# Attention's scores in a ring of two PSUM slots, with the turns in two banks of their own

### What is the reference?

```python
qkv = xn @ w_qkv + b_qkv
qkv = qkv.reshape(B, N, 3, NH, HD).transpose(2, 0, 3, 1, 4)
q, k, v = (qkv[0], qkv[1], qkv[2])
q = _ln(q, g_q)
k = _ln(k, g_k)
attn = jax.nn.softmax(jnp.einsum('bhqd,bhkd->bhqk', q, k) * HD ** (-0.5), axis=-1)
o = jnp.einsum('bhqk,bhkd->bhqd', attn, v)
```

### Which lines change?

The scores keep two slots, banks 0 to 3: unit u uses slot u mod 2 and waits for the exponential of unit u - 2. Banks 4 and 5 are for turns alone. Each turn becomes two single-bank pieces: o after pairs 3 and 4, q and k of the first two heads after pairs 8 and 9, of the second two after pairs 10 and 11. TensorE's order within a pair becomes scores, weighing, scores, piece. VectorE reads and releases each piece by itself, and divides the output in halves. Before the first group and behind the last one the turns are pieces as well.

```diff
-T_AFTER = {7: 0, 9: 1}
-O_AFTER = 3
-def ring_units():
-    at, pairs = 0, []
-    for v in range(16):
-        units = [("S", 2 * v, at), ("S", 2 * v + 1, at + 1)]
-        at += 2
-        if v == O_AFTER:
-            units.append(("O", 0, at))
-            at += 1
-        if v in T_AFTER:
-            units.append(("T", T_AFTER[v], at))
-            at += 1
-        pairs.append(units)
-    return pairs, -(-at // 3) * 3
-RING_PAIRS, RING_LEN = ring_units()
-RING_AT = {p: (kind, n) for pair in RING_PAIRS for kind, n, p in pair}
+O_PIECES = {3: 0, 4: 1}
+T_PIECES = {8: (0, 0), 9: (0, 1), 10: (1, 0), 11: (1, 1)}
+CHAIN = 4
...
-                act.activation(prob[:, u % 8, :], ps[:, 2 * slot_of(u):2 * slot_of(u) + 2, :].rearrange("p a q -> p (a q)"),
+                act.activation(prob[:, u % 8, :], ps[:, 2 * (u % 2):2 * (u % 2) + 2, :].rearrange("p a q -> p (a q)"),
...
-            def bank(slot, a):
-                return ps[:, 2 * slot + a, :]
-            def turn_qk(g_next, h, slot):
+            def turn_qk(g_next, h, a, bank):
                 pe.wait_ge(split_ready, 4 * g_next + 4)
-                for a in range(2):
-                    to = bank(slot, a).bitcast(F16)
-                    for t in range(TILES):
-                        mm = pe.transpose(to[:, P128 * t:P128 * t + P128],
-                                          qk_split[:, t, a, 2 * h:2 * h + 2, :].rearrange("p e r -> p (e r)"), ident16[:, :])
+                to = ps[:, bank, :].bitcast(F16)
+                for t in range(TILES):
+                    mm = pe.transpose(to[:, P128 * t:P128 * t + P128],
+                                      qk_split[:, t, a, 2 * h:2 * h + 2, :].rearrange("p e r -> p (e r)"), ident16[:, :])
                 mm.then_inc(t_psum, 1)
...
-            def slot_free(g, p, before, after):
-                back = (p - 3) % RING_LEN
-                while back not in RING_AT or back < p and (
-                        RING_AT[back][0] == "O" and not before or RING_AT[back][0] == "T" and not after):
-                    back = (back - 3) % RING_LEN
-                kind, n = RING_AT[back]
-                of = g if back < p else g - 1
-                if kind == "S":
-                    wait(pe, exp_done, 32 * of + n + 1)
-                elif kind == "T":
-                    wait(pe, op_ready, HP * of + HP + n + 1)
-                else:
-                    wait(pe, o_ready, of)
-            def scores(g, u, par, slot):
+            def scores(g, u, par):
                 kt, a, h = u // 4, u // 2 % 2, u % 2
+                wait(pe, exp_done, 32 * g + u - 1)
                 if u < 2:
-                    pe.wait_ge(op_ready, HP * g + h + 1)
+                    pe.wait_ge(op_ready, 2 * HP * g + 2 * h + 2)
                 for e in range(2):
                     rows = slice(ROWS * e, ROWS * e + ROWS)
-                    mm = pe.matmul(bank(slot, e), qk_op[rows, 1 - par, 1, h, P128 * kt:P128 * kt + P128],
+                    mm = pe.matmul(ps[:, 2 * (u % 2) + e, :], qk_op[rows, 1 - par, 1, h, P128 * kt:P128 * kt + P128],
                                    qk_op[rows, 1 - par, 0, h, 512 * a:512 * a + 512], start=True, stop=True,
                                    tile_position=(ROWS * e, 0))
                 mm.then_inc(s_ready, 1)
...
-            def turn_o(g, slot):
-                pe.wait_ge(oacc_ready, 2 * g + 2)
-                for t in range(TILES):
-                    mm = pe.transpose(bank(slot, t // 4)[:, P128 * (t % 4):P128 * (t % 4) + P128], o_acc[:, P128 * t:P128 * t + P128],
+            def turn_o(g, i):
+                pe.wait_ge(oacc_ready, 2 * g + 1 + i)
+                for t in range(4 * i, 4 * i + 4):
+                    mm = pe.transpose(ps[:, CHAIN + i, P128 * (t % 4):P128 * (t % 4) + P128], o_acc[:, P128 * t:P128 * t + P128],
                                       ident[:, :])
                 mm.then_inc(oT_psum, 1)
             def group_b(g, par, before, after):
                 for v in range(16):
-                    for kind, n, p in RING_PAIRS[v]:
-                        if kind == "S":
-                            slot_free(g, p, before, after)
-                            if not before and n == 2:
-                                pe.wait_ge(qkn_ready, 2 * NT)
-                                pe.wait_ge(v_kept, NT)
-                            scores(g, n, par, p % 3)
-                        elif kind == "T" and after:
-                            slot_free(g, p, before, after)
-                            turn_qk(g + 1, n, p % 3)
-                        elif kind == "O" and before:
-                            slot_free(g, p, before, after)
-                            turn_o(g - 1, p % 3)
-                        if kind == "S" and n % 2 == 1:
-                            if v >= PV_LAG:
-                                weigh_v(g, v - PV_LAG, par)
-                            elif before:
-                                weigh_v(g - 1, 16 - PV_LAG + v, 1 - par)
+                    scores(g, 2 * v, par)
+                    if v >= PV_LAG:
+                        if not before and v == PV_LAG:
+                            pe.wait_ge(qkn_ready, 2 * NT)
+                            pe.wait_ge(v_kept, NT)
+                        weigh_v(g, v - PV_LAG, par)
+                    elif before:
+                        weigh_v(g - 1, 16 - PV_LAG + v, 1 - par)
+                    scores(g, 2 * v + 1, par)
+                    if before and v in O_PIECES:
+                        i = O_PIECES[v]
+                        wait(pe, op_ready, 2 * HP * g + 2 * HP - 1 + i)
+                        turn_o(g - 1, i)
+                    if after and v in T_PIECES:
+                        h, a = T_PIECES[v]
+                        if h == 0:
+                            wait(pe, o_ready, 2 * g - 1 + a)
+                        else:
+                            pe.wait_ge(op_ready, 2 * HP * g + 2 * HP + 1 + a)
+                        turn_qk(g + 1, h, a, CHAIN + a)
...
-            def read_operands(g, par, h, slot):
-                dve.wait_ge(t_psum, HP * g + h + 1)
-                dve.tensor_scalar(qk_op[:, 1 - par, 0, h, :], ps[:, 2 * slot, :].bitcast(F16), q_factor[:, :], None, ALU.mult)
-                ins = dve.tensor_copy(qk_op[:, 1 - par, 1, h, :], ps[:, 2 * slot + 1, :].bitcast(F16))
-                ins.then_inc(op_ready, 1)
+            def read_operands(g, par, h, a, bank):
+                dve.wait_ge(t_psum, 2 * HP * g + 2 * h + a + 1)
+                src = ps[:, bank, :].bitcast(F16)
+                if a == 0:
+                    dve.tensor_scalar(qk_op[:, 1 - par, 0, h, :], src, q_factor[:, :], None, ALU.mult).then_inc(op_ready, 1)
+                else:
+                    dve.tensor_copy(qk_op[:, 1 - par, 1, h, :], src).then_inc(op_ready, 1)
...
-            def divide_output(g, slot):
-                dve.wait_ge(oT_psum, g + 1)
-                src = ps[:, 2 * slot:2 * slot + 2, :].rearrange("p a (t h d) -> p (a t) h d", h=HG, d=32)
-                dve.reciprocal(den_inv[:, :, :].unsqueeze(3), src[:, :, :, HD:HD + 1]).then_inc(den_ready, 1)
-                dve.wait_ge(den_ready, g + 1)
-                dve.tensor_tensor(o_tok[:, bass.ds(g, 1), :, :].rearrange("p g t (h d) -> p (g t) h d", d=HD), src[:, :, :, 0:HD],
-                                  den_inv[:, :, :].unsqueeze(3).broadcast_to([P128, TILES, HG, HD]), ALU.mult).then_inc(o_ready, 1)
-            units = [(kind, n, p % 3) for pair in RING_PAIRS for kind, n, p in pair if kind != "S"]
+            def divide_output(g, i):
+                dve.wait_ge(oT_psum, 2 * g + 1 + i)
+                src = ps[:, CHAIN + i, :].rearrange("p (t h d) -> p t h d", h=HG, d=32)
+                half = slice(4 * i, 4 * i + 4)
+                dve.reciprocal(den_inv[:, half, :].unsqueeze(3), src[:, :, :, HD:HD + 1]).then_inc(den_ready, 1)
+                dve.wait_ge(den_ready, 2 * g + 1 + i)
+                dve.tensor_tensor(o_tok[:, bass.ds(g, 1), half, :].rearrange("p g t (h d) -> p (g t) h d", d=HD), src[:, :, :, 0:HD],
+                                  den_inv[:, half, :].unsqueeze(3).broadcast_to([P128, 4, HG, HD]), ALU.mult).then_inc(o_ready, 1)
             def group_b(g, par, before, after):
                 if before:
                     read_output(g - 1)
-                for kind, n, slot in units:
-                    if kind == "T" and after:
-                        if n == 0:
-                            split_qk(g + 1)
-                        read_operands(g + 1, 1 - par, n, slot)
-                    if kind == "O" and before:
-                        divide_output(g - 1, slot)
+                    for i in range(2):
+                        divide_output(g - 1, i)
+                if after:
+                    split_qk(g + 1)
+                    for h in range(HP):
+                        for a in range(2):
+                            read_operands(g + 1, 1 - par, h, a, CHAIN + a)
```

(69 more changed lines are left out.)

### What did one profiled run look like?

One profiled execution on the slowest core, in us unless ns is written; L12 is line 12 of the kernel. 1 busy time (PEld: TensorE's weight loads), 2 busy tenths in 40 slices (PEclk: granted clock), 3 DMA queues, 4 the chain that ended last, 5 costly groups with the idle time before them and its releaser, 6 DMA issues.

```text
span 629.2 us, 13140 instructions
## 1 busy us (share of the span) xinstructions
PE 563.8 (90%) x4532; PEld 295.9 (47%) x4532; DVE 330.4 (53%) x1124; ACT 375.1 (60%) x629; POOL 166.7 (26%) x321
## 2 busy tenths in 40 slices
PE   5999998589969799999999999999849999999997
PEld 3667776246536322222222222222127766776676
DVE  3788766337876513131313131316356778777785
ACT  1003100157646899999999999999833433444332
POOL 5435310236865200000000000010042443424330
PEclk9999999999999999999999999999988999999999
DMA  8839018000000000003000000200000000000000
GB/s 180 206 80 271 6 8 30 2 2 1 2 2 0 1 1 2 2 5 101 0 0 0 0 0 0 60 24 1 1 2 2 20 19 17 14 10 19 19 10 30
DMA packets 10759, 18.03 MB, mean 29 GB/s; under 512 B 2138, under 2 KB 8858, under 8 KB 10427
## 3 DMA queue, kind: packets, MB, share of 16 engines
q1 hardware_dynamic: 10714, 17.46, 12.6%
HBM read 14.44 MB, written 2.36 MB: 27 GB/s over the span
## 4 chain that ended last, share of the span: by engine, by line
PE 51%; ACT 18%; issue 13%; DVE 11%; POOL 4%; ACTq 1%; DVEq 0%; DMA 0%; SPq 0%; POOLq 0%
ACT arena L862 12%; PE ps L1213 10%; PE ps L1200 6%; PE ps L1326 4%; PE ps L957 3%; PE ps L943 3%; PE ps L1135 3%; PE ps L1146 2%; ACT arena L904 2%; PE ps L985 2%; PE ps L959 2%; DVE arena L1708 2%; PE ps L1118 2%; PE ps L1221 1%; ACT arena L892 1%
## 5 line engine op out<-in xcount | busy, mean ns | idle before, releaser
L862 ACT ACTIVATE arena<-ps 128x1024 f32<-128x1024 f32 x256 | 238.1, 1064 | 6.3 <-PE ps L1200 4.5
L1213 PE MATMUL ps<-arena,v_op 128*32 128x512 f32 x1024 | 136.2, 604 | 0.5 <-ACT arena L862 0.5
L1200 PE MATMUL ps<-arena 64*128 64x512 f16 x512 | 89.2, 384 | 16.0 <-ACT arena L862 10.4
L1200 PEld LDWEIGHTS ps<-arena 64*128 64x128 f16 x512 | 21.6, 93 | 128.1 <-ACT arena L862 91.5
L1326 PE MATMUL ps<-arena 128*128 128x256 f16 x432 | 59.3, 279 | 5.1 <-DVE arena L1704 5.1
L916 ACT ACTIVATE arena<-ps,b_sb 128x256 f32<-128x256 f32 x72 | 33.0, 468 | 51.5 <-PE ps L1327 51.5
L1575 DVE COPY o_acc<-ps 128x512 f32<-128x512 f32 x16 | 11.1, 692 | 97.2 <-PE ps L1213 97.2
L1337 PE MATMUL ps<-arena 128*128 128x288 f16 x288 | 56.7, 286 | 0.0
L654 POOL COPY v_op<-v_all 128x576 f32 (+1 forms) x8 | 5.4, 671 | 180.8 <-PE ps L1213 180.8
L1326 PEld LDWEIGHTS ps<-arena 128*128 128x128 f16 x432 | 41.1, 99 | 16.6 <-issue 6.2
L1135 PE MATMUL ps<-arena 128*128 128x288 f16 x192 | 45.9, 304 | 0.0
(11 more groups left out here) (223 smaller groups left out, 989.4 us busy)
## 6 DMA issues: line engine op xcount, KB each, us to landing
arena<-in_W_fold SPq DMA_DIRECT2D x1, 2304.0 KB, 17.8
x_sb<-in_x SPq DMA_DIRECT2D x2, 1152.0 KB, 14.8
out<-arena SPq DMA_DIRECT2D x16, 144.0 KB, 1.8
arena<-in_w_mod SPq DMA_DIRECT2D x1, 1944.0 KB, 11.1
qkn<-in_w SPq DMA_DIRECT2D x1, 1296.0 KB, 6.4
qkn<-in_x_t SPq DMA_DIRECT2D x1, 1152.0 KB, 7.5
v_all<-in_x_t SPq DMA_DIRECT2D x1, 1152.0 KB, 22.6
qkn<-in_w SPq DMA_DIRECT2D x1, 1152.0 KB, 5.8
```

The costliest lines, as they stand in the source:

```text
L862: act.activation(prob[:, u % 8, :], ps[:, 2 * slot_of(u):2 * slot_of(u) + 2, :].rearrange("p a q -> p (a q)"), ACT.Exp, scale=HD ** -0.5). ...
L1200: mm = pe.matmul(bank(slot, e), qk_op[rows, 1 - par, 1, h, P128 * kt:P128 * kt + P128], qk_op[rows, 1 - par, 0, h, 512 * a:512 * a + 512], ...
L1213: mm = pe.matmul(ps[32 * h:32 * h + 32, 6 + a, :], v_op[:, par, kt, h, :], prob[:, (2 * w + h // 2) % 8, 512 * (h % 2):512 * (h % 2) + 512 ...
```

### How long did it take before?

| | |
|---|---|
| time, median of 3 runs | 632.06 us (631.84 to 632.19) |
| profiled execution: time, span | 630.96 us, 629.2 us |
| TensorE busy, whole span | 563.8 us (90%) |
| ScalarE busy, whole span | 375.1 us (60%) |
| exponentials (L862), 256 in all | 238.1 us busy, 1064 ns each |
| ScalarE idle ahead of them | 6.3 us, 4.5 of it ended by scores (L1200) |
| 240 to 275 us: ScalarE, TensorE busy | 33.95, 33.30 us of 35.00 |
| 300 to 330 us: ScalarE, TensorE busy | 29.07, 28.44 us of 30.00 |
| turning o (L1221), 8 transposes in the chain of waits | 1.02 us |

### What was expected?

With two slots a loop through ScalarE and TensorE sets most pairs, TensorE those with a piece: 16 x 1.92 + 0.7 = 31.4 us a group against 30.0. Sum 632.1 + 11.4 - 1 = 642.5 us, 8 in 10 between 636 and 647.

### Did it help?

New time over old: 1.0148, so slower.

The changed kernel takes 641.7 us (640.1 to 642.09), the kernel before 632.02 beside it: a ratio of 1.0148, 95% interval 1.0131 to 1.0166. It is slower by 9.7 us, near the forecast 642.5 and inside its range. The profiled execution took 640.1 us with a span of 638.4.

A forecast was written before the change was run, and what follows sets the result against it.

The forecast's parts named there:

- a loop closes through both engines: Scores and exponentials in attention: with two slots, waits between TensorE and ScalarE make a pair 1.92 us instead of 1.83, 1.4 a group.
- a pair with a piece is TensorE's: 2.04 us: Pairs with half a turn: scores 0.54, weighing 1.00, piece 0.50, so 0.12 over 1.92, six times a group: 0.7 us.
- The base: Attention before the change: a group's 32 exponentials take 30.0 us, some 0.6 more than 16 pairs of 1.83.
- the loss that goes: Around the turns in attention: some 0.6 us a group, 0.51 in one gap, goes as turns leave the ring.
- The weighing between the scores: TensorE's order within a pair: weighing, 1.00 us, now lies in the loop of waits; the third slot had kept it out.
- The halves at the end: Output division in halves: VectorE's copy overlaps the turn and gives back about 1 us, by estimate.

### Why was the prediction right?

**The outcome and its cause.** The kernel became slower by 1.48% (641.7 against 632.02 us), as forecast, because the ring of scores has two slots in place of three. Two kernels show it that have the same order of scores and weighing and the same whole turns after the same pairs: with three slots, the turns in the ring, 630.9 us; with two slots, the turns in banks of their own, 642.6 us. The missing slot costs in two ways. In every pair a loop of waits through both engines takes longer than ScalarE's own pace, 1.88 us against 1.82. And the third slot had let ScalarE live on scores written earlier while TensorE turned q, k and o; without it most of what a turn takes beyond the slack of its pair stalls ScalarE, whether it comes whole (642.6 us) or in halves (641.7 us).

**Where in a group the time went.** A group of 4 heads takes 31.93 us against 30.67. ScalarE alone, with a start every 0.91 us, would need 32 x 0.91 = 29.1. Of the 2.8 us above that, the loop is 16 x (1.88 - 1.82) = 1.0 and the six pieces, in pairs of 2.19 us that are TensorE's own time without a wait, 6 x (2.19 - 1.88) = 1.9. The kernel before lost 30.67 - 29.1 = 1.6: by the starts of its even exponentials, 2.13, 2.13 and 2.46 us behind its three turns make 1.3, and 2.21 at the start of a group, whose reason was not tested, makes 0.4. So the change added 1.0 us by the loop and 1.9 - 1.3 = 0.6 at the turns, while the 0.4 at the start of a group is no longer lost on top: of the net 1.26 the loop is the larger part, though the pieces cost more by themselves. With seven of the eight transposes left out of each of the four q and k pieces a group took 30.64 us, 0.32 less a piece, and the kernel 634.2 us.

**At least half of the loss is where the pieces stand.** With the same six pieces apart, a pair without one between any two, the kernel took 635.6 us, 0.76% above the kernel before instead of 1.48%; a group took 31.01 us instead of 31.93. Without a piece TensorE needs 1.59 us for a pair, ScalarE 1.82; that difference pays back part of a piece, if the next piece doesn't follow at once. The prediction gave no weight to the places.

**The step "a loop closes through both engines".** It holds: exponential, scores, weighing, the odd scores and two more starts of exponentials bound two pairs. Its size was off: 1.92 us a pair were forecast, 1.88 to 1.89 came. Two terms had been read where they were long: an exponential lasts 1.02 us and not 1.07 when the one ahead of it is out of the way, and from the load of scores to their exponential it is 0.44 us and not 0.51 behind a weighing, when no second scores follow directly. One was too short: from the end of an exponential to the scores that waited for it, the trace has 0.05 us in the kernel before (327.543 to 327.594) and in the changed one, not 0.03. With these the loop is 1.02 + 0.05 + 0.32 + 1.00 + 0.44 + 0.91 = 3.74 us, 1.87 a pair. The kernel with one transpose in each piece of q and k shows the loop almost by itself; the loads of every second even unit's scores there stand 3.74 us apart:

```profile
320.65 0.10 PEld L1160 LDWEIGHTS ps<-arena 64*128 64x128 f16 x2 [0.17 <-ACT arena L843]
...
324.39 0.10 PEld L1160 LDWEIGHTS ps<-arena 64*128 64x128 f16 x2 [0.17 <-ACT arena L843]
...
328.13 0.10 PEld L1160 LDWEIGHTS ps<-arena 64*128 64x128 f16 x2 [0.50 <-ACT arena L843]
```

The loop thus costs 0.06 x 16 = 1.0 us a group, not the forecast 1.4.

**The step "a pair with a piece is TensorE's: 2.04 us".** Right that it is TensorE's, too small by 0.15. Two scores were priced 0.54 together and the piece at half a turn, 0.50. But a piece parts scores that would have stood side by side, so each takes 0.32, and a piece alone takes 0.55: 0.32 + 1.00 + 0.32 + 0.55 = 2.19. Against pairs of 1.88 that is 0.31 x 6 = 1.9 us a group, not 0.7.

On such changes of shape the Trainium skill, TensorEngine Tiling (Array Packing), Key Properties, says that "Changing tiling mode (not just tile) drains the TensorE". The rows agree in direction: scores (64 x 128), weighing (128 x 32) and transposes (128 x 128) are three shapes, and a piece cut in half took 0.55 us where half of the whole turn is 0.50. What TensorE does at such a switch is in no row.

**The base.** The prediction took 30.0 us for a group before, with 0.6 lost around the turns (30.0 - 16 x 1.83 is 0.7); but that was 32 exponentials in a window 30 us wide, and a group was 30.67, with about 1.6 lost. So 31.4 - 30.0 = 1.4 us of extra time a group was forecast, and 31.93 - 30.67 = 1.26 measured, while its three terms were off by 0.4 (the loop, too large), 1.2 (the pieces, too small) and 1.0 (the loss that goes, too small), and the errors nearly cancelled. The mechanism was right; that the total came within 1 us was in good part luck.

**The weighing between the scores.** The prediction said that it "lies in the loop; the third slot had kept it out". That holds: put between the scores in the kernel before, which has three slots, it gave 630.9 us against 632.5, slightly faster. Taken out from between them in the changed kernel, it gave 646.4, some 4 to 5 us slower, since weighing and piece then stand back to back and leave ScalarE 1.55 us without new scores. Its pairs away from the pieces were no faster either (1.83 and 2.00 us in turn, by the starts of the even exponentials). So with two slots the other order is no way out; between the scores is the better place.

**What TensorE lost, the page tells as a gap of ScalarE.** The wait that repeats in each pair with a piece (0.21 us, released by the scores) is on the engine that should be full. The Trainium skill, Perfetto Trace Analysis, Optimization Strategy, says of such consistent bubbles that they can mean too little SBUF or PSUM for the next tile. It agrees here: PSUM's two banks moved from the ring to the turns are worth 11.7 us.

**The halves at the end gave back 0.9 us that nothing used.** The prediction took 1 us off for them, an estimate without a row behind it. In the traces the last division of an output ends 4.28 us after the last exponential before the change and 3.38 after it. But TensorE's next transposes begin 3.3 us after the last exponential's end in both (453.91 to 457.19 us, 462.52 to 465.79), as their loads show, the kernel before first:

```profile
457.19 0.20 PEld L1292 LDWEIGHTS ps<-ident,arena 128*128 128x128 f32 x2 [0.42 <-issue]
```

```profile
465.79 0.20 PEld L1256 LDWEIGHTS ps<-ident,arena 128*128 128x128 f32 x2 [0.92 <-issue]
```

From the last exponential's end to the end of the span it took 175.3 us before and 175.8 after. So nothing of this term shows in the time. Attention, from the start of the first exponential to that of the last, grew from 243.3 to 253.8 us, by 10.5, and the span by 9.2. The difference lies ahead of attention: its first exponential came at 207.7 us instead of 209.5, while in five other kernels whose preceding stage is the same it came at 208.3 to 211.3, so this is not put down to the change.

**About 1 us of the loss is, by estimate, a lower clock.** The first group took 32.4 us in the changed kernel, partly at a lower granted clock (0.95), and 31.2 us with the same work at 1.00 in the kernel with short pieces, whose first group still turns whole halves. The kernel with two slots and whole turns had 0.95 there too, so by estimate some 1 us of its 11.7 is that as well. Why the clock fell there was not tested.

### What carries over to other kernels?

Count slots of a ring by the longest other job that the producer does between two fills, not by producer and consumer alone: ScalarE needed 1.82 us a pair and TensorE 1.59, which looks like enough for two slots, yet each half turn of 0.55 us stalled ScalarE unless a third slot or a free pair behind it could pay it back. Then add up the loop that the slots close through both engines, in the order in which things will happen: 3.74 us for two pairs here, against 3.64 at ScalarE's pace. If a job must be cut into pieces for want of buffers, put the pieces apart, so that the slack of a plain pair falls behind each; that took away half of the loss here. Take the length of a round from an instruction that runs once a round, not from a window.

### What did the runs show of the hardware beyond that?

A score of two 64 x 128 tiles takes TensorE 0.32 us between other shapes, and two scores side by side take 0.54.

The first group of the changed kernel lost more than the others. Over it the granted clock was 0.95 of full, so that part of it ran at the lower level of 1.2 GHz, where the kernel before had 1.00. The windows from the first exponential on, of the kernel before and of the changed kernel (from:to us, us, busy time and instructions of PE, PEld, DVE, ACT and POOL, granted clock, DMA share, GB/s):

```profile
209.50:239.80 30.30, 26.16 (x208) 6.59 (x208) 7.33 (x14) 29.64 (x32) 1.41 (x2) 1.00 0.00 1
```

```profile
207.70:240.10 32.40, 28.76 (x212) 7.21 (x216) 7.49 (x14) 30.22 (x33) 1.41 (x2) 0.95 0.00 1
```

That group took 32.4 us although no output is turned in it, more than the 31.93 of the later ones. The same window of the kernel with short pieces, which does the same work in its first group:

```profile
211.30:242.50 31.20, 27.52 (x212) 7.22 (x216) 7.49 (x14) 30.17 (x33) 1.40 (x2) 1.00 0.00 1
```

TensorE was busy 21.33 of the 22.70 us ahead of that group in the changed kernel, and 23.11 of 24.50 in the kernel before. The three other kernels with two slots (whole turns, scores together, pieces apart) showed 0.95 in their first group as well, and the kernel with three slots and the weighing between the scores 1.00; what lowers the clock at that place was not tested.
